# Query and key split reordered by one chunk, input loaded and turned by batch, query rows of the first unit loaded before the key rows

## The edit

The input is loaded and turned by batch: batch 1 is loaded after the bases, and turned after the weights are made. The split runs one chunk ahead on both engines: ACT casts the first part of chunk n+1 before the second part of chunk n, DVE subtracts for chunk n+1 before the third part of chunk n. The loads of a unit are ordered as three of queries and three of keys; for unit 0 the query loads wait for the query stores alone, and the key loads for the key store. The semaphores of the stores are by queries and keys in place of by batch.

```diff
# SyncE
             store_parts(0)
-            sp.wait_ge(s_("parts_stored0"), 4 * 16)
...
-            def load_unit(u, slot):
+            def load_unit(u, slot, first=False):
+                if first:
+                    sp.wait_ge(s_("q_stored"), 3 * 16)
+                for n, (dst, parts, at, ap) in enumerate((
                         (qbuf[0:48, slot, :], ...),
+                        (qbuf[48:TOP, slot, :], ...),
+                        (qbuf[TOP:ROWS, slot, :], ...),
                         (kbuf[0:48, slot, :], ...),
-                        (qbuf[48:TOP, slot, :], ...),
                         (kbuf[48:TOP, slot, :], ...),
-                        (qbuf[TOP:ROWS, slot, :], ...),
-                        (kbuf[TOP:ROWS, slot, :], ...)):
+                        (kbuf[TOP:ROWS, slot, :], ...))):
+                    if first and n == 3:
+                        sp.wait_ge(s_("k_stored"), 16)
                     sp.dma_start(dst, ...)
...
             for u in range(3):
-                load_unit(u, u)
+                load_unit(u, u, u == 0)
             store_parts(1)
# GpSimd: load_twin(u, slot, first) in the same way, two query loads, then two key loads
# ScalarE
-            for b in range(B):
+            def load_x(b):
                 act.dma_start(xres[:, b * 8:b * 8 + 8, :], ...).then_inc(s_(f"x_loaded{b}"), 16)
+            load_x(0)
             for j, n in enumerate("qkvo"):
                 act.dma_start(basis[32 * j:32 * j + 32, :], ...)
+            load_x(1)
...
+            part1(0)
+            for n in range(8):
+                if n + 1 < 8:
+                    part1(n + 1)
+                part2(n)
# VectorE
-            for c in range(1, NCH, 2):
+            def copy_xT(c):
                 dve.wait_ge(s_("xT_done"), c + 1)
                 v.tensor_copy(xT[:, c * CH:(c + 1) * CH], bank[c][:, :])
+            copy_xT(1)
             ... # wcos, wcosT, weff, biasT
+            copy_xT(3)
+            residue(0)
+            for n in range(8):
+                if n + 1 < 8:
+                    residue(n + 1)
+                part3(n)
# TensorE
-            pe.wait_ge(s_("x_loaded"), 32)
-            for c in range(NCH):
+            def x_T(b):
+                pe.wait_ge(s_(f"x_loaded{b}"), 16)
+                for c in (2 * b, 2 * b + 1):
                     ...
+            x_T(0)
             ... # wcosT, weff
-            pe.wait_ge(s_("xT_copied_a"), 2)
-            pe.wait_ge(s_("xT_copied_v"), 2)
+            x_T(1)
             ... # biasT
             for b in range(B):
+                pe.wait_ge(s_("xT_copied_a"), b + 1)
+                pe.wait_ge(s_("xT_copied_v"), b + 1)
                 for w in range(2):
                     ...
```

More of the change, by code:

```diff
@@ L284, in ln_end, with split_chunk @@
                 last.then_inc(s_(ready), 1)
+        def split_chunk(n):
+            b, w, h = n // 4, n // 2 % 2, n % 2
+            return (q_split, k_split)[w], w, 2 * b + h
         block = ctx.enter_context(nc.Block())
@@ L341, in store_parts @@
                                          ap=[[3 * HD * L, HEADS], [L, HD], [1, L]]),
-                                 q_split[:, part, b * L:(b + 1) * L]).then_inc(s_(f"parts_stored{b}"), 16)
+                                 q_split[:, part, b * L:(b + 1) * L]).then_inc(s_("q_stored"), 16)
                 sp.wait_ge(s_("split_done"), 4 * b + 4)
                 sp.dma_start(bass.AP(tensor=k_parts_d.tensor, offset=b * HEADS * HD * 3 * L, ap=[[3 * L, P], [1, 3 * L]]),
-                             k_split[:, :, b * L:(b + 1) * L]).then_inc(s_(f"parts_stored{b}"), 16)
+                             k_split[:, :, b * L:(b + 1) * L]).then_inc(s_("k_stored"), 16)
             store_parts(0)
-            sp.wait_ge(s_("parts_stored0"), 4 * 16)
             sp.wait_ge(s_("qk_cleared"), 1)
-            def load_unit(u, slot):
-                for dst, parts, at, ap in (
+            def load_unit(u, slot, first=False):
+                if first:
+                    sp.wait_ge(s_("q_stored"), 3 * 16)
+                for n, (dst, parts, at, ap) in enumerate((
                         (qbuf[0:48, slot, :], q_parts_d, 0, [[L, 2 * HD], [0, 3], [1, L]]),
+                        (qbuf[48:TOP, slot, :], q_parts_d, 2 * HD * L, [[L, HD], [0, 2], [1, L]]),
+                        (qbuf[TOP:ROWS, slot, :], q_parts_d, 2 * HD * L, [[L, HD], [1, L]]),
                         (kbuf[0:48, slot, :], k_parts_d, 0, [[0, 2], [L, 3 * HD], [1, L]]),
-                        (qbuf[48:TOP, slot, :], q_parts_d, 2 * HD * L, [[L, HD], [0, 2], [1, L]]),
                         (kbuf[48:TOP, slot, :], k_parts_d, 0, [[3 * L, HD], [L, 2], [1, L]]),
-                        (qbuf[TOP:ROWS, slot, :], q_parts_d, 2 * HD * L, [[L, HD], [1, L]]),
-                        (kbuf[TOP:ROWS, slot, :], k_parts_d, 2 * L, [[3 * L, HD], [1, L]])):
+                        (kbuf[TOP:ROWS, slot, :], k_parts_d, 2 * L, [[3 * L, HD], [1, L]]))):
+                    if first and n == 3:
+                        sp.wait_ge(s_("k_stored"), 16)
                     sp.dma_start(dst, bass.AP(tensor=parts.tensor, offset=u * HD * 3 * L + at, ap=ap))\
@@ L395, in _ @@
             for u in range(3):
-                load_unit(u, u)
+                load_unit(u, u, u == 0)
             store_parts(1)
             load_max(MAXT_READ, 0, 0)
-            sp.wait_ge(s_("parts_stored1"), 4 * 16)
+            sp.wait_ge(s_("q_stored"), 6 * 16)
+            sp.wait_ge(s_("k_stored"), 2 * 16)
             def unit(i, s, last, first=False):
@@ L524, in stage_v, with load_twin @@
                 return g.tensor_copy(vst[:, s, :, 0:HD], src[:, bass.ds(u, 1), :, :].rearrange("p o k d -> p (o k) d"))
-            def load_twin(u, slot):
-                for dst, parts, at, ap in (
+            def load_twin(u, slot, first=False):
+                if first:
+                    pool.wait_ge(s_("q_stored"), 3 * 16)
+                for n, (dst, parts, at, ap) in enumerate((
                         (q2[TOP:TOP + 48, slot, :], q_parts_d, 0, [[L, 2 * HD], [0, 3], [1, L]]),
+                        (q2[TOP + 48:P, slot, :], q_parts_d, 2 * HD * L, [[L, HD], [0, 2], [1, L]]),
                         (k2[TOP:TOP + 48, slot, :], k_parts_d, CH, [[0, 2], [L, 3 * HD], [1, CH]]),
-                        (q2[TOP + 48:P, slot, :], q_parts_d, 2 * HD * L, [[L, HD], [0, 2], [1, L]]),
-                        (k2[TOP + 48:P, slot, :], k_parts_d, CH, [[3 * L, HD], [L, 2], [1, CH]])):
+                        (k2[TOP + 48:P, slot, :], k_parts_d, CH, [[3 * L, HD], [L, 2], [1, CH]]))):
+                    if first and n == 2:
+                        pool.wait_ge(s_("k_stored"), 16)
                     pool.dma_start(dst, bass.AP(tensor=parts.tensor, offset=u * HD * 3 * L + at, ap=ap))\
@@ L543, in split_max @@
                     .then_inc(s_("max_split"), 1)
-            pool.wait_ge(s_("parts_stored0"), 4 * 16)
             for u in range(2):
-                load_twin(u, u)
+                load_twin(u, u, u == 0)
             pool.wait_ge(s_("v_copied"), 4)
@@ L612, in unit @@
                     load_twin(u + 4, s)
-            pool.wait_ge(s_("parts_stored1"), 4 * 16)
+            pool.wait_ge(s_("q_stored"), 6 * 16)
+            pool.wait_ge(s_("k_stored"), 2 * 16)
             for s in range(4):
@@ L716, in _, with part1, part2 @@
             ch = Chain(act, s_("act_chain"))
-            for b in range(B):
+            def load_x(b):
                 act.dma_start(xres[:, b * 8:b * 8 + 8, :],
-                              a["L0_attn_x"][b].rearrange("(t p) c -> p t c", p=P)).then_inc(s_("x_loaded"), 16)
+                              a["L0_attn_x"][b].rearrange("(t p) c -> p t c", p=P)).then_inc(s_(f"x_loaded{b}"), 16)
+            load_x(0)
             for j, n in enumerate("qkvo"):
                 act.dma_start(basis[32 * j:32 * j + 32, :], a[f"L0_attn_basis_{n}"]).then_inc(s_("basis_loaded"), 16)
+            load_x(1)
             act.wait_ge(s_("args_ready"), 1)
             sc.activation(wtmp[:, 1, :], wtmp[:, 0, :], ACT.Sin).then_inc(s_("sin_done"), 1)
-            for c in range(0, NCH, 2):
+            for c in (0, 2):
                 act.wait_ge(s_("xT_done"), c + 1)
                 sc.copy(xT[:, c * CH:(c + 1) * CH], bank[c][:, :]).then_inc(s_("xT_copied_a"), 1)
[L727 to L735, removed]
+            def part1(n):
+                split, w, c = split_chunk(n)
+                act.wait_ge(s_("qk_done"), n + 1)
+                sc.copy(split[:, 0, c * CH:(c + 1) * CH], bank[4 * w + c][:, :]).then_inc(s_("part1_done"), 1)
+            def part2(n):
+                split, w, c = split_chunk(n)
+                act.wait_ge(s_("resid_done"), n + 1)
+                sc.copy(split[:, 1, c * CH:(c + 1) * CH], resid[:, n % 4, :]).then_inc(s_("part2_done"), 1)
+            part1(0)
[3 more added lines that the diff above has]
+                part2(n)
             for c in range(NCH):
```

(28 more changed lines are left out.)

## The computation

```python
def holo_linear(x, basis, phase, amp):
    resonance = jnp.einsum('bli,hi->blh', x, basis)
    w = amp * jnp.cos(phase)
    return jnp.einsum('blh,oh->blo', resonance, w)

# x is [2, 1024, 128]; 16 heads of 8
q = split_heads(holo_linear(x, basis_q, phase_q, amp_q))
k = split_heads(holo_linear(x, basis_k, phase_k, amp_k))
v = split_heads(holo_linear(x, basis_v, phase_v, amp_v))
attn = jnp.einsum('bhqd,bhkd->bhqk', q, k) * scale
out = jnp.einsum('bhqk,bhkd->bhqd', jax.nn.softmax(attn, axis=-1), v)
x = _layernorm(x + holo_linear(out, basis_o, phase_o, amp_o))
...
```

## The kernel as it stood

| | before |
|---|---|
| median of three runs | 962.42 us |
| the profiled execution's own time | 961.26 us |
| span of that execution | 959.6 us |
| busy: PE / DVE / ACT / POOL | 79% / 77% / 49% / 41% |
| chain that ended last: PE / DVE / issue / POOL / DMA | 39% / 35% / 12% / 5% / 4% |
| from the span's start to the first score matmul | 39.77 us |

### One profiled run, no edit

How to read it: one execution, slowest core, us unless ns; L and a number is a source line. 1 busy time by engine, 2 the same in 40 slices (tenths; PEclk the granted TensorE clock), 3 DMA queues, 4 the chain that set the end, 5 groups by cost and what they waited for, 6 DMA issues and landing times.

```text
span 959.6 us, 12348 instructions
## 1 busy us (share of the span) xinstructions
PE 757.4 (79%) x3664; PEld 301.3 (31%) x3664; DVE 742.0 (77%) x1187; ACT 470.8 (49%) x550; POOL 395.6 (41%) x511
## 2 busy tenths in 40 slices
PE   5369999999999999988669983964667766678783
PEld 3212222222222222245547771321222222225211
DVE  3589999999999999666011225878999999998758
ACT  2237777777777777734213222784323323231452
POOL 3526533322333222005714543008987787570000
PEclk9659999999999999997979996956999989899997
DMA  5652122212222113120124413023544434420131
GB/s 125 203 210 53 53 54 56 53 49 53 55 53 57 50 53 93 44 59 26 52 59 125 120 55 99 3 91 132 198 157 149 153 129 162 147 88 1 44 74 58
DMA packets 57431, 83.79 MB, mean 87 GB/s; under 512 B 16211, under 2 KB 35078, under 8 KB 57382
## 3 DMA queue, kind: packets, MB, share of 16 engines
q1 hardware_dynamic: 44450, 66.19, 22.4%
q0 software_dynamic: 9472, 11.09, 4.0%
q10 hardware_dynamic: 3460, 5.89, 1.7%
HBM read 63.58 MB, written 16.16 MB: 83 GB/s over the span
## 4 chain that ended last, share of the span: by engine, by line
PE 39%; DVE 35%; issue 12%; POOL 5%; DMA 4%; ACT 3%; SPq 1%; DVEq 0%; ACTq 0%; POOLq 0%
DVE arena L1029 13%; PE pair L1436 10%; PE pair L1424 7%; PE pair L1519 7%; DVE arena L1288 7%; DVE arena L1282 5%; PE pair L1625 4%; PE pair L1614 4%; POOL slot_x_d L639 3%; POOL arena L703 1%; DVE xnum L283 1%; DVE ln_stats L271 1%; PE pair L1680 1%; DVE arena L1347 1%; DVE xT L1348 1%
## 5 line engine op out<-in xcount | busy, mean ns | idle before, releaser
L1029 DVE TENSOR_REDUCE arena<-pair 128x1 f32<-128x512 f32 x512 | 327.0, 685 | 20.2 <-PE pair L1426 16.8
L753 ACT ACTIVATE arena<-pair 128x1024 f32<-128x1024 f32 x256 | 248.2, 1021 | 94.9 <-PE pair L1436 94.8
L703 POOL TENSOR_TENSOR arena<-arena 128x1024 f32<-128x1024 f32 x64 | 149.9, 2355 | 47.8 <-DVE arena L1282 43.5
L1282 DVE TENSOR_TENSOR_SCAN arena<-pair,arena 128x1024 f32<-128x1024 f32 x64 | 145.7, 2277 | 2.6 <-POOL arena L703 2.6
L908 ACT ACTIVATE pair<-arena,alog 128x1024 f32<-128x1024 f32 x64 | 71.5, 1118 | 148.8 <-DVE arena L1282 148.8
L1519 PE MATMUL pair<-arena 128*32 128x512 f32 x1024 | 136.8, 606 | 0.6 <-ACT arena L753 0.6
L1738 PE MATMUL pair<-arena,ident 128*128 128x512 f32 x256 | 127.9, 624 | 11.7 <-DVE arena L1294 11.7
L1436 PE MATMUL pair<-arena 99*128 99x512 bf16 x512 | 134.8, 386 | 0.1
L1424 PE MATMUL pair<-arena 64*128 64x512 bf16 x256 | 102.8, 402 | 30.2 <-DVE arena L1029 22.6
L1426 PE MATMUL pair<-arena 64*128 64x512 bf16 x256 | 102.9, 402 | 0.0
L1729 PE MATMUL pair<-arena,sel 96*128 96x512 bf16 x128 | 40.6, 400 | 72.3 <-DVE arena L1288 66.3
(11 more groups left out here) (262 smaller groups left out, 953.5 us busy)
## 6 DMA issues: line engine op xcount, KB each, us to landing
arena<-b_rows_d SPq DMA_DIRECT2D x64, 512.0 KB, 3.6
arena<-in_L_ffn_w SPq DMA_DIRECT2D x16, 256.0 KB, 2.9
arena<-q_parts_d SPq DMA_DIRECT2D x32, 96.0 KB
arena<-q_parts_d POOLq DMA_DIRECT2D x32, 96.0 KB, 2.4
arena<-k_parts_d SPq DMA_DIRECT2D x32, 96.0 KB
arena<-xT SPq DMA_DIRECT2D x12, 256.0 KB
slot_x_d<-zero ACTq DMA_DIRECT2D x4, 645.0 KB, 8.9
arena<-slot_x_d SPq DMA_DIRECT2D x8, 322.5 KB, 4.1
```

The costliest lines, as they stand in the source:

```text
L703: g.tensor_tensor(dBu[:, k % HRING, :], du[:, q, :], Bs[:, k % HRING, :], ALU.mult)\
L753: sc.activation(probs[:, kt % NPROB, :], st_pair[kt % 2][:, :], ACT.Exp, scale=SCALE)\
L1029: v.reduce_max(mx[:, mslot, n // 2, n % 2:n % 2 + 1], ring_bank[item % 3], AX).then_inc(s_("ring_read"), 1)
L1282: v.tensor_tensor_scan(hh[:, k % HRING, :], dA_pair[k % 2][:, :], dBu[:, k % HRING, :], 0.0, ALU.mult, ALU.add)\
```

## Forecast, written ahead of the run

The prediction took one chain to the first score pass, with TensorE idle for the last key load, to bound the first 40 us; 1.0 plus 1.9 less 0.3 left 2.6 us, so 959.8 us (957.3 to 961.8).

## On the chip

New time over old: 0.9972, so close to no change.

| | before | after |
|---|---|---|
| median of 20 runs | 962.31 us (959.57 to 964.16) | 958.76 us (956.45 to 961.94) |
| ratio after / before | | 0.9972, 95% interval 0.9962 to 0.9983 |
| the profiled execution's own time, its span | 961.26 us, 959.6 us | 961.17 us, 959.5 us |
| query stores issued from, last one landed | 23.50, 28.14 us | 23.46, 28.31 us |
| key store issued, landed | 26.42, 30.37 us | 25.43, 30.28 us |

The kernel is faster by 0.28%, 1.6 to 3.7 us by the interval. The two profiled executions differ by 0.1 us all the same: the one before was 1.05 us under the median of its kernel, the one after 2.41 us over that of its own. So the traces are compared step by step, mostly in the first 60 us, and the medians decide on the whole.

A forecast was written before the change was run, and what follows sets the result against it.

The forecast's parts named there:

- the sum of 2.6 us: First 40 us: at most 2.9 us together from key store and query loads, less 0.3 us for shared DMA engines.
- first term: Split of the chunks: a faster split brings the key store from 26.42 to about 25.45, 1.0 us.
- the second: Loads of unit 0: three query loads issued while keys are stored move the last key load forward by about 1.9 us.
- the 0.3 us taken off for contention: Deduction from 2.9 us because query loads and key store share the DMA engines.
- the chain: First 40 us: input and weights, split of four chunks, key store, loads of unit 0, first score pass.
- TensorE waits for the last key load: Before the first score pass: TensorE stands idle 7.6 us; gains before that point should move everything behind it.
- about 1.45 us a chunk: Split: DVE runs two operations of 0.69 us back to back instead of 2.05 us a chunk, less a fill.
- the weights come about a microsecond earlier: Before the split: weights come about a microsecond earlier, as DVE no longer copies the second batch ahead of them.
- The strongest way to the other side: Loads and key store wait for each other in the DMA engines; time 963.5 us; slower was given 0.07.

## Looking back

### Why the prediction was right, and which step failed

The prediction was 959.8 us (957.3 to 961.8), 2.6 us less than before; measured were 958.76 us, and 1.6 to 3.7 us less by the interval. The main cause is the new order of the loads: the query loads of unit 0, the first pair of batch and head, go out while the key store is on its way, so that the first score matmul comes 3.05 us earlier (36.72 in place of 39.77 us). With the loads alone changed the kernel took 958.82 us (ratio to before 0.9976), within the noise the whole gain (0.9972); with everything but the loads changed it took 962.34 us (1.0015), none of it.

That the sum of 2.6 us came so near is in part luck. Its first term, 1.0 us for an earlier key store, brought 0.09; the second, 1.9 us for the query loads, brought 2.39; and the 0.3 us taken off for contention turned into 0.57 us gained, which the runs do not credit to the change.

- **That TensorE waits for the last key load, and that what the chain gains there moves everything behind it: right for the wait and the medians, not for every execution.** In the changed kernel's profile the lead of 3.04 us stood whole at the row maxima of the first two units, which DVE takes from the scores. At the third it had shrunk to 1.50 us, with TensorE at half its clock (0.5, 1.2 GHz) until 67.34 us, where it had been until 67.44 us before, although the transposed scores, from which on TensorE was busy with hardly a pause, began 2.68 us earlier (59.11 in place of 61.79). The rest, 1.44 us at the end of the attention, shrank behind it, where the clock was at 0.50 from 432.56 to 436.08 us and had been at 1.0 before; the spans of the two profiled executions differ by 0.1 us. With the loads alone the clock rose at 61.86 us and the lead grew from 3.80 to 4.18 us. That this is the clock fits the traces but was not isolated: 32 matmuls put in ahead of the first pass did not keep the clock up through it. The Trainium skill says in "TensorE: Matmul & The Clock Gate" (Part 1) that the count of matmuls at the lower clock varies from run to run of one kernel; the traces here are of closely related kernels and agree: between the first transposed scores and the rise lay 8.23 us in the changed kernel and 3.88 with the loads alone.
- **That DVE, one chunk ahead, needs about 1.45 us a chunk for its two subtractions instead of 2.05: right, and too cautious.** It was 1.20 us. The keys were split 2.58 us earlier (23.81 against 26.39), 1.17 of it by the split and 1.41 by the earlier projection.
- **That the key store goes out 1.0 us earlier, of which contention with the query stores may take a part: the step that failed.** It went out 0.99 us earlier, as said, and landed 0.09 us earlier (30.28 against 30.37). Next to nothing was left, and the query loads were not to blame: without them in its way it also landed at 30.28. It took 4.85 us in place of 3.96, which fits a wait behind the query stores: from 24.80 to 28.20 us the DMA engines were at shares of 0.94 and 1.00, and in every trace the key store landed 1.9 us or more behind the last query store. So contention took nine tenths of the 1.0 us, and in the changed kernel it is the start of the query stores that sets the landing: they started at 23.46 us, behind SyncE's queue of weight loads, while their data had been ready since 21.41. With 22 of those loads moved behind the attention, the key store landed at 27.07 us and the kernel took 956.98 us; with the same move and the old split and input it landed at 30.34 and took 959.21 us. So the split and the input are worth something only when the queue lets them through; how much is open, as the clock rose 1.64 us earlier in the profile of the faster one. The Trainium skill's rules in "DMA: Bandwidth & Descriptors" (Rules for kernel authors) say that spreading DMAs over several issuing engines saves sequencer issue time and no bandwidth. No run spread them; what issue time was worth here is shown by the 22 loads, which held SyncE from 11.89 to 23.42 us.
- **That the query loads under the key store bring 1.9 us: right, 2.39 us.** From the key store's landing to the issue of the last key load it was 3.95 us before (30.37 to 34.32) and 1.56 after (30.28 to 31.84). Some 2.0 us are the three query loads; most of the rest is SyncE's work between landing and first load, 0.42 us before, 0.10 after.
- **That 0.3 us are lost as loads and store share the DMA engines: not seen.** The last key load landed in 4.63 us in place of 5.20. The remaining 0.57 us of the 3.05 lie here, but in the runs with the new order this load took 4.07 to 5.50 us, so they are not credited to the change.
- **That the weights come about a microsecond earlier: right in kind, twice the size, and without effect on the time.** DVE's product of sine and amplitude began at 9.42 us in place of 11.50, the query projection at 13.97 in place of 15.38, 2.08 and 1.41 us, and all of it ended in front of SyncE's queue.

The strongest way to the other side, that loads and store only wait for each other, did not come about: the key store took 4.85 us with the query loads beside it and without them.

### What to carry to other kernels

When a round trip through memory stands on the path, wait for each tensor by itself and let its loads be issued while the next one is stored; here that alone was worth 0.24% of the kernel (0.08 to 0.40% by the interval). Before an earlier producer is counted as a gain, look at when its consumer's queue is free: SyncE's queue was busy until 23.4 us, so keys that were split 2.6 us earlier moved nothing until that queue was cleared. Where executions of one kernel differ by 5 us, find the step in the trace by its start times and judge the time by medians.

### What the runs showed of the hardware

- DVE's subtractions of 128x512 without a wait between them start 0.60 us apart, although each is shown with 0.68 us.
- The granted clock rose from 0.5 to 1.0 between 3.76 and 8.55 us after TensorE began the transposed scores that it then worked on with hardly a pause, in seven traces of closely related kernels; the two longest delays (8.23 and 8.55 us) had the two longest periods from second to third row maxima (14.65 and 14.43 us), the others 12.73 to 13.18.
- The stores of batch 0 (1.5 MB) kept the 16 DMA engines at shares of 0.94 and 1.00 in the changed kernel (287 and 354 GB/s, 24.80 to 26.40 and 26.40 to 28.20 us) and at 0.98 and 1.03 with the 22 loads moved (343 and 397 GB/s from 22.60 to 24.80 and 24.80 to 26.40, the last with the first query loads issued). The Trainium skill gives 435 GB/s as the ceiling of the ports to SBUF and about 358 as the limit that binds between HBM and SBUF ("DMA: Bandwidth & Descriptors", Where 436 GB/s comes from); these stretches stay below the first, and the 397 GB/s over 1.6 us, on one core, lie above the second, so here the measurement decides.
